# Two bias vectors of the attention stage: from bias products on TensorE to float32 adds on GpSimd

### What is the reference?

```python
def reference(x, ...):          # x is 16 x 1024 x 256, float32
    x = x + mamba(layernorm(x), ...)
    x = x + ffn(layernorm(x), weight, bias)
    x = x + attention(layernorm(x), W_attn, b_attn, W_proj, b_proj)   # 16 heads of 16, causal
    x = x + ffn(layernorm(x), weight, bias)
    return x

def attention(x, ...):
    ...
    return y @ W_proj + b_proj

def ffn(x, weight, bias):
    # x and weight are rounded to FP6 with a scale for each 32 values
    ...
    return xd @ wd.T + bias
```

### Which lines change?

The bias of the output projection (`b_proj` and the part of `b_attn` for v, multiplied by `W_proj`) and the bias of the ffn are laid out in float32 on all 128 partitions (`bias_sb`). In the attention stage `proj` and `ffn3` have no bias product; GpSimd adds the bias to `x_b` instead, two tiles at a time: `mid_bias` after the rows are loaded and before `add2`, `out_bias` after `apply3` has read all rows and before `add3`. VectorE waits for these adds. The first stage keeps its ffn bias product; the one-time preparation makes one split row set in place of two.

```diff
--- before.py
+++ after.py
@@ -149,7 +149,8 @@
     "state_proj": 1, "state_ready": 1,
     "dt_proj": 2 * NC, "b_proj": 2 * NC, "dt_exp": 2 * NC, "ub_ready": 2 * NC, "dt_capped": NC,
     "dt_log": NC, "decay": NC, "scanned": NC, "skipped": NC, "gated": NC,
-    "branch0": NU, "residual0": NU, "quant1": NHALF * QZ, "branch1": NU, "residual1": NU,
+    "branch0": NU, "residual0": NU, "quant1": NHALF * QZ, "mid_biased": NU, "out_biased": NU,
+    "branch1": NU, "residual1": NU,
     "qk_proj": 8, "qk_hi": 8, "qk_rest": 8, "qk_mid": 4, "qk_lo": 4, "v_proj": NU, "v_ready": NU,
     "v_loaded": 16, "mid_loaded": 16,
     "max_scores": NG * NMI, "max_read": NG * (NMI + 1), "max_split": NG * 2, "max_turned": NG, "max_copied": NG,
@@ -199,7 +200,8 @@
         one = sb("one", [P, 1])
         ones_h = sb("ones_h", [B3, P], BF16)
         b_ffn_h = sb("b_ffn_h", [B3, D], BF16)
-        b_att_h = sb("b_att_h", [B3, D], BF16)
+
+        bias_sb = sb("bias_sb", [P, 2, D])
         w_ffn_t = sb("w_ffn_t", [P, KC, D])
         w_proj_sb = sb("w_proj_sb", [P, KC, D])
         ps = ctx.enter_context(nc.psum_tensor("ps", [P, 8, BANK], F32))
@@ -207,6 +209,10 @@
         def bias_rows(out_cols, rows, start=False, stop=True):
 
             return nc.tensor.matmul(out_cols, ones_h[:], rows[:], start=start, stop=stop)
+
+        def add_bias(b, tiles):
+
+            return nc.gpsimd.tensor_tensor(tiles, tiles, bias_sb[:, b:b + 1, :].to_broadcast([P, 2, D]), ALU.add)
 
         def small_chain(dve, s, name, stats, small, first=0, last=SMALL):
 
@@ -314,7 +320,7 @@
             rest = fsb("rest", [P, 2, T])
             v_aug = fsb("v_aug", [P, NT, NH, HS + 1])
 
-            b_rows = rest[0:B3, 0, 0:2 * D].rearrange("p (b d) -> p b d", b=2)
+            b_left = rest[0:B3, 0, 0:D]
 
             first_loads = [
                 (xn[:, 0:KC, :], w_ffn.rearrange("(o p) n -> p o n", p=P)),
@@ -322,8 +328,8 @@
                 (w_attn_sb[:], w_attn.rearrange("(k p) n -> p k n", p=P)),
                 (b_v[:], b_attn[2 * D:3 * D].rearrange("(c p) -> p c", p=P)),
                 (w_proj_sb[:], w_proj.rearrange("(k p) n -> p k n", p=P)),
-                (b_rows[:, 0, :], b_ffn.partition_broadcast(B3)),
-                (b_rows[:, 1, :], b_proj.partition_broadcast(B3)),
+                (bias_sb[:, 0, :], b_ffn.partition_broadcast(P)),
+                (bias_sb[:, 1, :], b_proj.partition_broadcast(P)),
             ]
             loads = [
                 (w_in_sb[:], w_in.rearrange("(k p) n -> p k n", p=P)),
@@ -338,7 +344,7 @@
             ]
 
             split_h = part[0:B3, 0, 0, 0:D]
-            PREP_TURN = 16
+            PREP_TURN = 15
 
             with nc.Block() as block:
                 @block.sync
@@ -397,7 +403,6 @@
                     done(nc.vector.memset(one[:], 1.0))
                     done(nc.vector.memset(ones_h[:], 1.0))
                     done(nc.vector.memset(b_ffn_h[:], 0.0))
-                    done(nc.vector.memset(b_att_h[:], 0.0))
 
 
                     nc.vector.memset(stats1[:], 1.0).then_inc(stats_made, 1)
@@ -434,17 +439,14 @@
 
 
                     dve.wait_ge(prep_pe, 2)
-                    done(nc.vector.tensor_tensor(b_rows[:, 1, :], b_rows[:, 1, :], ps[0:B3, 1, 0:D], ALU.add))
-                    for b, rows in ((0, b_ffn_h), (1, b_att_h)):
-                        for m in range(3):
-                            r = slice(32 * m, 32 * m + 1)
-                            full = b_rows[:, b, :]
-                            if m < 2:
-                                done(nc.vector.tensor_copy(rows[r, :], full[r, :]))
-                                done(nc.vector.tensor_copy(split_h[:], full))
-                                done(nc.vector.tensor_tensor(full, full, split_h[:], ALU.subtract))
-                            else:
-                                done(nc.vector.tensor_copy(rows[r, :], full[r, :]))
+                    done(nc.vector.tensor_tensor(bias_sb[:, 1, :], bias_sb[:, 1, :], ps[:, 1, 0:D], ALU.add))
+                    done(nc.vector.tensor_copy(b_left, bias_sb[0:B3, 0, :]))
+                    for m in range(3):
+                        r = slice(32 * m, 32 * m + 1)
+                        done(nc.vector.tensor_copy(b_ffn_h[r, :], b_left[r, :]))
+                        if m < 2:
+                            done(nc.vector.tensor_copy(split_h[:], b_left))
+                            done(nc.vector.tensor_tensor(b_left, b_left, split_h[:], ALU.subtract))
 
                 @block.tensor
                 def _(pe):
@@ -465,7 +467,7 @@
                                                        xn[:, KC + o, k * P:(k + 1) * P], ident[:])
                     last.then_inc(prep_pe, 1)
                     for k in range(KC):
-                        last = nc.tensor.matmul(ps[0:B3, 1, 0:D], b_v[:, k:k + 1].to_broadcast([P, B3]),
+                        last = nc.tensor.matmul(ps[:, 1, 0:D], b_v[:, k:k + 1].to_broadcast([P, P]),
                                                 w_proj_sb[:, k, :], start=k == 0, stop=k == KC - 1)
                     last.then_inc(prep_pe, 1)
 
@@ -1273,9 +1275,8 @@
                         for a in range(2):
                             cols = ps[:, bank, a * D:(a + 1) * D]
                             for k in range(KC):
-                                nc.tensor.matmul(cols, y_t[:, k, a * P:(a + 1) * P], w_proj_sb[:, k, :],
-                                                 start=k == 0, stop=False)
-                            last = bias_rows(cols, b_att_h)
+                                last = nc.tensor.matmul(cols, y_t[:, k, a * P:(a + 1) * P], w_proj_sb[:, k, :],
+                                                        start=k == 0, stop=k == KC - 1)
                         last.then_inc(sem["branch2"], 1)
 
                     def turn3(s, u, bank=O_BANK):
@@ -1291,9 +1292,8 @@
                         for a in range(2):
                             t, cols = 2 * u + a, ps[:, bank, a * D:(a + 1) * D]
                             for k in range(KC):
-                                nc.tensor.matmul(cols, xt_c[:, k, t * P:(t + 1) * P], w_ffn_t[:, k, :],
-                                                 start=k == 0, stop=False)
-                            last = bias_rows(cols, b_ffn_h)
+                                last = nc.tensor.matmul(cols, xt_c[:, k, t * P:(t + 1) * P], w_ffn_t[:, k, :],
+                                                        start=k == 0, stop=k == KC - 1)
                         last.then_inc(sem["branch3"], 1)
 
                     def last_pieces(s, par, at_unit):
@@ -1522,10 +1522,30 @@
                                                 channel_multiplier=-1).then_inc(sem["causal"], 1)
 
                     nc.gpsimd.memset(q_stack[STACK:P, :, :], 0.0).then_inc(q_cleared, 1)
+                    def mid_bias(s, par):
+
+                        pool.wait_ge(sem["mid_loaded"], at("mid_loaded", s, 16))
+                        for u in range(NU):
+                            add_bias(1, x_b[:, par, 2 * u:2 * u + 2, :]).then_inc(sem["mid_biased"], 1)
+
+                    def out_bias(s, par):
+
+                        pool.wait_ge(sem["applied3"], at("applied3", s, NT))
+                        for u in range(NU):
+                            add_bias(0, x_b[:, par, 2 * u:2 * u + 2, :]).then_inc(sem["out_biased"], 1)
+
                     for s in range(n_seq):
                         for y in range(NG * NSET):
                             if DIAGONAL[y % NSET]:
                                 causal(s, y)
+                            if s >= 1 and y == HALF_END[0]:
+                                mid_bias(s - 1, 1 - s % 2)
+                            if s >= 2 and y == NSET + HALF_END[0]:
+                                out_bias(s - 2, s % 2)
+                            if s == n_seq - 1 and y == 3 * NSET + HALF_END[0]:
+                                out_bias(s - 1, 1 - s % 2)
+                                mid_bias(s, s % 2)
+                    out_bias(n_seq - 1, 1)
 
                 @block.vector
                 def _(dve):
@@ -1567,8 +1587,7 @@
                                                 ALU.mult).then_inc(sem["normalised"], 1)
 
                     def add2(s, par, b, bank=O_BANK):
-                        if b == 0:
-                            dve.wait_ge(sem["mid_loaded"], at("mid_loaded", s, 16))
+                        dve.wait_ge(sem["mid_biased"], at("mid_biased", s, b + 1))
                         dve.wait_ge(sem["branch2"], at("branch2", s, b + 1))
                         tiles = x_b[:, par, 2 * b:2 * b + 2, :]
                         nc.vector.tensor_tensor(tiles, tiles, ps[:, bank, :].rearrange("p (a d) -> p a d", a=2),
@@ -1587,6 +1606,7 @@
                         quantise(dve, s, "quant3", "applied3", (half + 1) * TPH, xn_c, xq_c, qs_c, half, parts)
 
                     def add3(s, par, u, bank=O_BANK):
```

(1 more changed line is left out.)

### What did one profiled run look like?

The page is one execution under the profiler, slowest core; times in us unless marked ns, Lnnn a source line. Parts: engine busy times, 40 slices in busy tenths (PEclk is TensorE's granted clock), DMA queues, the critical chain, the costliest instruction groups (busy, mean ns, idle before and its releaser), DMA issues.

```text
span 3744.0 us, 62316 instructions
## 1 busy us (share of the span) xinstructions
PE 3537.1 (94%) x21960; PEld 1920.6 (51%) x21960; DVE 3199.1 (85%) x5943; ACT 2379.0 (64%) x4226; POOL 354.0 (9%) x524
## 2 busy tenths in 40 slices
PE   6999999999999997799999999999999999999997
PEld 3555555555555554244455455445545545545544
DVE  6899999999999986788988988888888898898884
ACT  5566666666666653376766766666666676676664
POOL 0000000000000000211111111111111111111110
PEclk8999999999999998799999999999999999999999
DMA  2122222222222211744433443444334433444311
GB/s 81 40 86 93 88 79 88 79 82 79 79 79 89 92 68 57 140 67 75 72 67 69 76 84 53 72 86 70 60 79 74 73 72 64 74 75 81 52 30 46
DMA packets 160024, 278.11 MB, mean 74 GB/s; under 512 B 26928, under 2 KB 77296, under 8 KB 151600
## 3 DMA queue, kind: packets, MB, share of 16 engines
q1 hardware_dynamic: 159792, 275.02, 32.5%
HBM read 172.18 MB, written 101.71 MB: 73 GB/s over the span
## 4 chain that ended last, share of the span: by engine, by line
PE 47%; DVE 9%; ACT 3%; issue 1%; DMA 0%; SPq 0%; DVEq 0%
PE ps L1250 12%; PE ps L1211 12%; PE ps L1233 11%; DVE m_part L1537 6%; PE ps L1294 3%; PE ps L1276 3%; PE ps L1215 3%; ACT prob L1436 2%; PE ps L1259 1%; PE ps L209 1%; PE ps L1285 1%; ACT xn_c L1454 1%; DVE xn_c L277 1%; DVE xq_c L272 0%; DVE qs_c L263 0%
## 5 line engine op out<-in xcount | busy, mean ns | idle before, releaser
L1436 ACT ACTIVATE prob<-ps 128x512 f32<-128x512 f32 (+1 forms) x2432 | 1270.5, 581 | 697.1 <-PE ps L1233 587.3
L1537 DVE TENSOR_REDUCE m_part<-ps 128x1 f32<-128x512 f32 (+3 forms) x2432 | 1448.2, 654 | 249.1 <-PE ps L1215 136.6
L1211 PE MATMUL ps<-k_stack,q_stack 96*128 96x512 bf16 (+3 forms) x3072 | 851.6, 331 | 58.7 <-DVE m_part L1537 35.3
L1233 PE MATMUL ps<-q_stack,k_stack 128*128 128x512 bf16 (+3 forms) x3072 | 817.3, 326 | 8.1 <-issue 3.8
L1250 PE MATMUL ps<-prob,v_sb 128*17 128x512 f32 (+3 forms) x6144 | 570.9, 489 | 0.0
L1520 POOL TENSOR_SCALAR_AFFINE_SELECT prob<-prob 128x512 f32<-128x512 f32 x512 | 333.4, 663 | 1843.1 <-ACT prob L1436 1843.1
L531 PE MATMUL ps<-xt,w_in_sb 128*128 128x512 f32 x1024 | 466.0, 603 | 30.5 <-ACT xc_pad L764 23.3
L1211 PEld LDWEIGHTS ps<-k_stack,q_stack 96*128 96x128 bf16 x3072 | 288.1, 97 | 378.7 <-DVE m_part L1537 229.5
L1233 PEld LDWEIGHTS ps<-q_stack,k_stack 128*128 128x128 bf16 x3072 | 268.4, 97 | 255.6 <-ACT prob L1436 78.1
L1215 PE MATMUL ps<-mask_qk,ident_h 128*128 128x128 bf16 x2048 | 396.0, 222 | 0.0
L531 PEld LDWEIGHTS ps<-xt,w_in_sb 128*128 128x128 f32 x1024 | 190.9, 192 | 264.3 <-issue 211.1
(11 more groups left out here) (143 smaller groups left out, 4266.9 us busy)
## 6 DMA issues: line engine op xcount, KB each, us to landing
parts_dram<-part SPq DMA_DIRECT2D x192, 256.0 KB, 2.1
q_stack<-parts_dram SPq DMA_DIRECT2D x384, 128.0 KB, 4.5
k_stack<-parts_dram SPq DMA_DIRECT2D x384, 128.0 KB, 7.0
v_dram<-v_aug SPq DMA_DIRECT2D x16, 1088.0 KB, 4.2
v_sb<-v_dram SPq DMA_DIRECT2D x16, 1088.0 KB, 6.0
x_ahead<-in_L_attn_a_x SPq DMA_DIRECT2D x16, 1024.0 KB, 6.3
x_res<-in_L_attn_a_x SPq DMA_DIRECT2D x16, 1024.0 KB, 7.5
mid_dram<-x_mid SPq DMA_DIRECT2D x16, 1024.0 KB, 5.0
```

Source lines behind the costliest of these rows:

```text
L1211: last = nc.tensor.matmul(out_cols, q_stack[0:STACK, h, qt * P:(qt + 1) * P], k_stack[0:STACK, h, seg * BANK:seg * BANK + w], start=True, ...
L1233: last = nc.tensor.matmul(ps[:, E_BANK[x % 3], m * w:(m + 1) * w], k_stack[:, h, kb * P:(kb + 1) * P], q_stack[:, h, q0:q0 + w], start=Tru ...
L1436: nc.scalar.activation(prob[:, y % PROBS, j * PACK[i]:(j + 1) * PACK[i], 0:w], ps[:, E_BANK[x % 3], 0:PACK[i] * w].rearrange("p (h q) -> p ...
L1537: nc.vector.tensor_reduce(m_part[:, seg, j:j + heads, qt], src, axis=AX.X, op=ALU.max, negate=True).then_inc(sem["max_read"], 1)
```

### How fast was the old version?

| what | value |
| --- | --- |
| time, median of 3 runs | 3747.99 us (3747.75 to 3748.95) |
| time of the profiled execution | 3745.89 us |
| span of its profile | 3744.0 us |
| TensorE matmul busy | 3537.1 us (94%) |
| VectorE busy | 3199.1 us (85%) |
| ScalarE busy | 2379.0 us (64%) |
| GpSimd busy | 354.0 us (9%) |
| mean granted TensorE clock | 0.983 |
| busy in 1900 to 3500 us, a stretch of the attention stage | TensorE 1567.67, VectorE 1372.31, ScalarE 1065.84, GpSimd 248.47 of 1600 us |

### What was expected?

The prediction took TensorE to bound the attention stage: of about 28 us for 256 removed products it counted on 20 us, plus about 1 us from the preparation, giving 3727 us, with 3716 to 3744 us in 8 cases of 10.

### Faster or slower?

New time over old: 0.9919, so faster.

| what | before | after |
| --- | --- | --- |
| time, median | 3748.42 us (3747.75 to 3748.95, 4 runs) | 3716.05 us (3712.89 to 3718.72, 4 runs) |
| time of the profiled execution | 3745.89 us | 3712.89 us |
| span of its profile | 3744.0 us | 3710.7 us |

The kernel is faster: the ratio of the times is 0.9919, 95% interval 0.9907 to 0.9931, which is 26 to 35 us.

A forecast was written before the change was run, and what follows sets the result against it.

The forecast's parts named there:

- TensorE bounds the stage: Attention stage: the chain of waits from 1900 us on runs mostly over TensorE's matmuls, with 8.8% over VectorE's maxima.
- A product takes about 0.11 us: Projection and ffn of the attention stage: each bias product takes about 0.11 us of TensorE's time, about 28 us for 256.
- Only three quarters of it come back: Attention stage: part of the 28 us turns into TensorE's wait for VectorE to free a bank, leaving a 20 us gain.
- A shorter preparation gives 1 us: One-time preparation: its shortening gains about 1 us.
- The GpSimd adds cost nothing: Attention stage: 128 GpSimd adds, 0.7 to 1.4 us each, at most 11 us in a sequence, make no mask or residual add late.
- GpSimd and VectorE do not disturb each other: Attention stage: no visible disturbance, as the residual add beside today's masks is steady at 686 to 689 ns.
- strongest way to the other side: Attention stage: adds hold VectorE off memory, 180 us in all, a fourth reaching TensorE; about 3765 us; slower had chance 0.07.

### Why the kernel became faster, and where the prediction was right or wrong

**The main cause.** The change took 256 small matmuls from TensorE, the products that had added the two biases, and nothing else moved the time by an amount that can be measured, to within some 4 us: with the same products put back, holding zeros, beside the new GpSimd adds the kernel took 3745.83 us, the time of the kernel before (ratio 1.0001, 0.9992 to 1.0011); with both products and adds away it took 3714.38 us, against 3716.05 us for the changed kernel (0.9920 and 0.9919 of the kernel before on the same chip). By the lengths of the groups of heads a product costs 0.11 us of TensorE's time, 29 us for all 256; by the runs with and without them, 31.5 us less 0.8 for the adds, it is 30.7 us, which agrees within their spread.

**The forecast and the measured time.** The forecast was 3727 us, with a range of 3716 to 3744, and the measured time is 3716.05 us. It lies 0.05 us inside the range, while single executions spread from 3712.89 to 3718.72 us: that the range holds is luck. The forecast gain was 21 us, the measured one 32 us.

**TensorE bounds the stage: right.** The groups of heads that lost two products are 0.20 to 0.23 us shorter and those that lost six 0.68 to 0.69 us.

**A product takes about 0.11 us: right, though read from the wrong distance.** The prediction took it from the distance between the starts of the product and of the next matmul. The groups give 0.10 to 0.115 us. But that distance is not all of the price: products over half of the columns showed a distance of 0.06 us and cost 0.087, three quarters of the full price, because the float32 matmuls behind them became slower. The Trainium skill, in "TensorE: Matmul & The Clock Gate", section "Back-to-back issue gap", says that in a stream of weight loads and matmuls the spacing is set by both. By that, a matmul of few columns is worth more to remove than its columns; the trace agrees, with 0.087 us at 128 columns and 0.114 at 256, but which of the two sets the step was not measured apart.

**Only three quarters of it come back: wrong, and this is the term of the sum that failed.** It was put at 20 us and is 29. The prediction argued that TensorE already waits some 13 us in a sequence for VectorE to read the maxima, so that part of any gain would turn into more of that wait. All of the gain came back: one block of the projection on TensorE, up to the scores behind it, is 0.23 us shorter (2.01 and 1.78 us), and the groups of heads with one such block are 0.20 to 0.23 us shorter. These are TensorE's waits for VectorE in one whole sequence before (total, times, longest):

```profile
PEld ps L1211 <- DVE m_part L1537: 13.6, 28, 1.2
...
PE ps L1211 <- DVE m_part L1537: 2.5, 5, 0.9
```

and after:

```profile
PEld ps L1213 <- DVE m_part L1557: 13.9, 29, 1.2
...
PE ps L1213 <- DVE m_part L1557: 2.4, 5, 0.9
```

They are 16.1 and 16.3 us. In the changed kernel without its GpSimd adds they are 13.6 and 2.3 us, 15.9 together: with the products gone and nothing added the wait has not grown at all. The one wait more comes with the adds: it stands as well where the products are put back beside them (13.9 and 2.5 us). This fits the order of the work. The maxima that VectorE reads are TensorE's own products, so a burst of them starts when TensorE gets there, and starts earlier when a product ahead of it is gone; the wait inside the burst keeps its length. Around one projection, the last wait ahead of it is 0.48 us and the next one behind it 0.85 us, in both traces. The bias products stood outside these bursts: 0.11 us ahead of a burst is 0.11 us off the whole. Only a wait that would have to grow at that spot could take from the gain. VectorE has little left only in the second group of heads, where it is busy for 31.2 of 32.4 us, and even there the group without the adds is 32.34 us in place of 32.57, the full 0.23 us shorter. With 29 us in place of 20, and nothing for the preparation, the forecast would have been 3719 us.

**A shorter preparation gives 1 us: wrong.** The first store of rows leaves at 145.92 us before and 145.90 after. The two profiles do differ by 2.9 us at the start of the stage's second sequence (1673.2 and 1670.2 us), but that point lay anywhere from 1667.0 to 1673.0 us in the experiments' profiles, whose preparation and first stage are the changed kernel's but for one small memset. It belongs to the execution and not to the change.

**The GpSimd adds cost nothing: right in effect, wrong in its reason.** An add took 1.27 us, inside the 0.7 to 1.4 us of the estimate, no mask came later for them (TensorE waits 3.7 us in all for masks, which it did not before, but just as much when the adds are left out), and the adds cost 0.8 us at the very end. But the prediction said that GpSimd and VectorE do not disturb each other, from the residual add, which is indeed as steady as before (medians of 687 and 686 ns). That instruction reads PSUM for one of its two inputs. Those of the rounding to FP6, with everything in SBUF, are held up: in the last ffn the scaling of 0.18 us took 1.23 and the multiplication of 1.23 us took 2.05. The trace of the kernel before had already shown it, beside the masks. In a second group of heads, two masks that take 1.22 us elsewhere take 2.20, and the multiplication that starts beside them 1.52 in place of 1.23 us:

```profile
2372.04 2.20 POOL L1520 TENSOR_SCALAR_AFFINE_SELECT prob<-prob 128x512 f32<-128x512 f32 x2 [0.34 <-ACT prob L1436]
...
2372.23 1.52 DVE L277 TENSOR_TENSOR xn_c<-xq_c,qs_c 128x1024 f32<-128x1024 fp8e4 x1
```

In the middle of the stage the changed kernel's adds hold up one scaling in a sequence, 0.65 in place of 0.17 us, and end 1.5 us before the second half of the rounding begins; with them VectorE is busy for 3202.4 us in the whole run, without them for 3195.5, and a second group lasts 0.01 us longer. With the ffn's adds doubled, 5 us more of GpSimd in a sequence, they run into it, the second group of heads takes 35.2 in place of 32.4 us, and the kernel 3756.09 us; with all adds doubled it took 3786.59 us, 70 us over the changed kernel and 40 over the one before beside it. In both, TensorE's longest wait for VectorE in a second group grew to 2.7 us. With all adds doubled the granted clock was 0.55, near the lower of its two levels (1.2 GHz), in the 3 us behind one such wait. Its mean over the second group is below 1.00 in 10 of 13 sequences there, and in 1 of 13 with the ffn's adds alone doubled; such a group takes 36.5 us and more.

The Trainium skill states this in "SBUF — State Buffer", section "Who interferes with whom": a VectorE instruction with two SBUF inputs, or in a mode that uses both ports, and a GpSimd instruction that reads SBUF exclude each other, and the second to start fully blocks until the first has ended. The trace with the ffn's adds doubled agrees in both directions (VectorE 2.37 in place of 1.22 us, GpSimd 2.25 in place of 1.26 us). The prediction's strongest way to the other side, GpSimd holding VectorE off memory by 180 us in all, for a time of some 3765 us, was thus a real mechanism. It added 7 us to VectorE's busy time and not 180, as most of the adds run beside reductions and other work that they do not hold up.

What stays open is small. The 2.9 us at the start of the stage are of the execution, as said. The last sequence and the tail are 6.3 us shorter in the two profiles, where 40 products at 0.114 us are 4.6. About 1.7 us of it, by estimate, is the granted clock, 0.93 for 25 us before and 1.00 after. That dip belongs to the execution: it stands at the same place, 0.91 over 20 us, in the profiles of all six kernels of the experiments, with the products and without them, and is missing only from this one of the changed kernel. With the dip in both, the stretch behind the last full sequence is 188.0 us before and 182.5 us with neither products nor adds; 0.9 of those 5.5 us stay without an account. Nor is it settled why the clock fell in ten second groups of the kernel with all adds doubled and in one of the kernel with the ffn's alone, behind the same wait of 2.7 us.

### What carries over to other kernels?

Where one engine bounds a stage, small work taken from it came back in full here, as it stood outside the places where that engine waits; look at the wait at that spot, not at the sum of waits. When work moves to an idle GpSimd, ask what VectorE runs at the same moment and where its operands lie: reductions, and adds that read PSUM, were untouched, while scalings, casts and two-input instructions on SBUF alone were held up, by up to nearly an add's whole length. Look for such pairs in the trace of before, and not at one instruction that happens to be steady. And measure the room: this change was worth 32 us with 1.5 us to spare in each sequence, and 5 us more of the same GpSimd work in a sequence turned it into a loss of 11 us.

### What did the runs show of the hardware?

- VectorE and GpSimd take turns on SBUF, instruction by instruction: beside adds a 128x32 scaling of 0.17 us took up to 1.24 us, a 128x32 cast 1.18 in place of 0.18 us, a 128x1024 rounding 2.37 in place of 1.22 us, and a GpSimd add 2.25 in place of 1.26 us; two masks took 2.20 in place of 1.22 us beside a VectorE multiplication of two SBUF inputs. Reductions of 128x1024 in SBUF beside them kept their 1.21 us.
- A GpSimd add of two float32 operands of 128x512 takes 1.27 us, nearly twice its mask over the same size (0.66 us) and VectorE's add from PSUM (0.69 us).
- A bfloat16 product of 96 rows among float32 matmuls costs 0.114 us with 256 columns and 0.087 us with 128.
- The granted clock was 0.55 in the 3 us behind a wait of 2.7 us in an otherwise full stretch, and 0.88 in the next 3; around the same wait in three other sequences of that kernel the mean of the whole group stayed at 1.00.
